# Moving w_down's preparation later in the lists of four engines of an attention and feed-forward kernel

**Profiler page.** How to read it: one execution, slowest core, us unless ns; L and a number is a source line. 1 busy time by engine, 2 the same in 40 slices (tenths; PEclk the granted TensorE clock), 3 DMA queues, 4 the chain that set the end, 5 groups by cost and what they waited for, 6 DMA issues and landing times.

```text
span 210.6 us, 4307 instructions
## 1 busy us (share of the span) xinstructions
PE 156.8 (74%) x1374; PEld 90.5 (43%) x1382; DVE 158.3 (75%) x288; ACT 134.6 (64%) x270; POOL 114.8 (55%) x290
## 2 busy tenths in 40 slices
PE   0003846929799698998989898899989977953864
PEld 0002335615455345654555464556446534422322
DVE  5778974574869599879978997998898893364381
ACT  4106255755677786788688778869777786862331
POOL 4038367028313678658676865875386266276140
PEclk9999975885999999999999999999999999997595
DMA  5935863975213430522243052315000000000000
GB/s 153 268 108 173 247 218 89 387 216 159 52 28 96 134 77 2 185 73 74 68 162 80 28 166 79 89 38 191 27 1 5 29 2 7 25 0 3 25 0 25
DMA packets 15707, 19.95 MB, mean 95 GB/s; under 512 B 2597, under 2 KB 14005, under 8 KB 14677
## 3 DMA queue, kind: packets, MB, share of 16 engines
q1 hardware_dynamic: 11397, 14.43, 22.9%
q10 hardware_dynamic: 4288, 5.24, 7.8%
HBM read 15.20 MB, written 4.19 MB: 92 GB/s over the span
## 4 chain that ended last, share of the span: by engine, by line
PE 27%; POOL 26%; DMA 12%; issue 12%; DVE 9%; ACT 6%; SPq 5%; ACTq 1%; POOLq 1%; DVEq 0%
PE psO L480 6%; POOL hw L323 5%; PE psB L464 5%; DMA w_sb<-in_L_ffn_w_down_dram 5%; PE psA L450 5%; POOL hq L1034 4%; DMA q_stack<-mt 3%; PE psG L586 3%; DVE h L869 3%; PE psG L549 3%; DVE gu L858 2%; ACT th L690 2%; SPq L360 2%; DMA k_scratch<-k_parts 2%; POOL hrms L1017 2%
## 5 line engine op out<-in xcount | busy, mean ns | idle before, releaser
L779 DVE TENSOR_REDUCE mneg<-psA 128x2 f32<-128x512 f32 x128 | 82.3, 679 | 12.4 <-PE psA L450 11.9
L620 ACT ACTIVATE probs<-psB 128x512 f32<-128x512 f32 x128 | 73.1, 596 | 18.4 <-PE psB L464 17.8
L450 PE MATMUL psA<-k_stack,q_stack 120*128 120x256 bf16 x256 | 52.4, 294 | 17.4 <-DMA q_stack<-q_scratch 17.4
L464 PE MATMUL psB<-q_stack,k_stack 128*128 128x256 bf16 x256 | 50.2, 281 | 5.3 <-DMA q_stack<-mt 3.4
L450 PEld LDWEIGHTS psA<-k_stack,q_stack 120*128 120x128 bf16 x256 | 22.8, 104 | 31.9 <-issue 24.7
L480 PE MATMUL psO<-probs,vt 128*32 128x256 f32 x512 | 35.1, 393 | 1.0 <-ACT probs L620 1.0
L464 PEld LDWEIGHTS psB<-q_stack,k_stack 128*128 128x128 bf16 x256 | 22.9, 101 | 18.0 <-ACT probs L620 5.8
L323 POOL TENSOR_TENSOR hw<-h,lnw 128x512 f32<-128x512 f32 x15 | 19.2, 1280 | 19.7 <-DVE h L869 12.0
L480 PEld LDWEIGHTS psO<-probs,vt 128*32 128x32 f32 x512 | 13.5, 110 | 13.8 <-issue 6.8
L858 DVE SCALAR_TENSOR_TENSOR gu<-th,psG 128x512 f32<-128x512 f32 x15 | 10.3, 688 | 9.2 <-ACT th L690 9.2
L690 ACT ACTIVATE th<-psG,tscale 128x512 f32<-128x512 f32 x15 | 10.3, 689 | 6.6 <-PE psG L549 6.6
(11 more groups left out here) (138 smaller groups left out, 257.5 us busy)
## 6 DMA issues: line engine op xcount, KB each, us to landing
k_stack<-k_scratch SPq DMA_DIRECT2D x21, 192.0 KB
q_stack<-q_scratch SPq DMA_DIRECT2D x21, 192.0 KB
q_scratch<-q_parts SPq DMA_DIRECT2D x24, 64.0 KB, 2.2
k_scratch<-k_parts SPq DMA_DIRECT2D x21, 64.0 KB, 2.1
w_sb<-in_L_ffn_w_gate_dram ACTq DMA_DIRECT2D x1, 1024.0 KB, 6.4
w_sb<-in_L_ffn_w_up_dram ACTq DMA_DIRECT2D x1, 1024.0 KB, 6.3
w_sb<-in_L_ffn_w_down_dram ACTq DMA_DIRECT2D x1, 1024.0 KB, 9.7
out_dram<-y_sb SPq DMA_DIRECT2D x8, 128.0 KB, 1.8
```

What stands on the lines that cost most here:

```text
L450: mm = pe.matmul(psA[n % A_BANKS][:, qt * L:(qt + 1) * L], q_stack[0:A_ROWS, t % NBUF, bh, qt * P:(qt + 1) * P], k_stack[0:A_ROWS, t % NBU ...
L464: mm = pe.matmul(psB[b % 2][:, lt * L:(lt + 1) * L], k_stack[:, t % NBUF, bh, lt * P:(lt + 1) * P], q_stack[:, t % NBUF, bh, :], start=Tru ...
L620: act.activation(probs[:, b % RING, :], psB[b % 2][:, :], ACT.Exp, scale=SCALE).then_inc(s_exp, 1)
L779: dve.tensor_reduce(mneg[:, k % MBUF, QT * (bh % HALF):QT * (bh % HALF + 1)], psA[n % A_BANKS][:, :].rearrange("p (q l) -> p q l", q=QT), ...
```

**Old kernel.**

| what | value |
| --- | --- |
| time, median of 3 runs | 211.65 us (210.22 to 212.16) |
| the profiled execution: its own time, its span | 212.44 us, 210.6 us |
| busy: TensorE, VectorE, ScalarE, GpSimd | 156.8, 158.3, 134.6, 114.8 us |
| ScalarE's exponential of one unit, mean (L620) | 0.596 us |
| ScalarE's copy of w_down's block 4 (L668) | 1.02 us |
| GpSimd's rounding of w_down (L968), from 51.24 us | 1.98 us |
| VectorE's reciprocal of w_down's mean (L788), from 48.07 us | 0.16 us |
| ScalarE's two copies to `vt` (L731), from 50.81 us | 0.45 us each |
| TensorE's granted clock, mean | 0.933 of full speed |

**Reference program.**

```python
def weight_quant(w):
    s = 1.0 / jnp.clip(jnp.mean(jnp.abs(w)), EPS, None)
    return jnp.clip(jnp.round(w * s), -1.0, 1.0) / s
...
x = x + gamma * attention(layernorm(x), ctx, ctx)      # x, ctx: (16, 64, 256), 8 heads of 8 rows
a = layernorm(x)
h = silu(bit_linear(a, w_gate)) * bit_linear(a, w_up)  # w_gate, w_up: (1024, 256)
x = x + bit_linear(rms_norm(h, ln_weight), w_down)     # w_down: (256, 1024)
```

**Modification.** Seven of the half-steps at which w_down is prepared are set later; no operation is changed. At its new place the sum stands in ScalarE's list directly ahead of the copy of the row maxima (`ACT_M`, half-step 52). GpSimd's neighbours in its list stay the same. On ScalarE, block 4's copy now stands behind the copy of the first tile's attention output (`ACT_O`, 62), and on VectorE block 5's copy now stands ahead of the first tile's normalisation (`DVE_NORM`, 66), behind its reciprocals (`DVE_DEN`, 64).

```diff
-ACT_WS, PE_W, DVE_W, POOL_WQ, DVE_WQ = (-8, 22, 44), (3, 26, 46), (3, 26, 46), (22, 28, 54), (25, 34, 58)
-WB = {28: 0, 32: 1, 36: 2, 40: 3, 60: 4, 62: 5}
+ACT_WS, PE_W, DVE_W, POOL_WQ, DVE_WQ = (-8, 22, 52), (3, 26, 54), (3, 26, 54), (22, 28, 55), (25, 34, 60)
+WB = {28: 0, 32: 1, 36: 2, 40: 3, 62: 4, 66: 5}
```

**Forecast.** The prediction took 44 to 66 us to be bound by in-order lists waiting on one another. Terms of +0.3 - 1.0 + 1.0 + 0.7, or +1.0 us, plus a quarter for a slow clock, gave 212.9 us, range 211.0 to 214.5.

**Effect.** Change in run time: +0.75%.

| | kernel before | changed kernel |
| --- | --- | --- |
| median | 212.33 us (20 runs) | 214.25 us (20 runs) |
| profiled execution: time, span | 212.44 us, 210.6 us | 212.15 us, 210.3 us |
| ratio | 1 | 1.0075, 95% interval 1.005 to 1.0099 |

The changed kernel is slower by 0.75%, or 1.6 us (0.0075 x 212.33). The profiled execution was the changed kernel's fastest, so its span says nothing of the loss; single stretches have to be compared.

A forecast was written before the change was run, and what follows sets the result against it.

The forecast's parts named there:

- the +1.0 us: First tile's chain: +0.3 (late transposes), -1.0 (TensorE ahead), +1.0 (block 4's copy), +0.7 (block 5's copy), or +1.0 us.
- the quarter of a microsecond for a slow clock: TensorE, from 53 us: waiting anew for the later sum may bring a slow-clock stretch, up to 1 us, counted a quarter.
- ScalarE meets another wait at once, for `xhat`: ScalarE's copy to `q_parts`: needs `xhat`, finished by GpSimd at 48.51 us regardless, so it starts only 0.6 us earlier.
- The moved sum fills what is won: ScalarE up to the copy to `mt`: `vt` copies 0.9, exponentials 1.2, sum 2.1 us; 53.1 against 53.25 us.
- w_down's chain has lost its slack: Behind the moved sum, through rounding and limits: block 4's transposes start at about 57.8 against 57.46 us, +0.3 us.
- The unit that TensorE is ahead: TensorE, a unit further on, leaves block 5 for later: some 1.0 us saved up to the attention output's transposes.
- Block 5's copy lands ahead of the normalisation: VectorE's copy, 0.69 us, leaves an idle stretch and lands on the path ahead of the normalisation: +0.7 us.
- The other side: Without the wait the clock stays high and the exponential behind the `vt` copies keeps its 1.9 us: 209.8 us.

**Why the prediction came true, and where its steps missed.**

The forecast was 212.9 us, 0.6% over the 211.65 us then known; measured were 214.25 us against 212.33 us for the kernel before in the same series, a ratio of 1.0075 (1.005 to 1.0099). Direction and size hold, but in part by luck: of the +1.0 us that had been added up for the chain of the first tile 0.18 us stood in the trace, and the quarter of a microsecond for a slow clock was 1.63 us, so that two errors made up for each other.

The main cause, as far as the runs show it, is in two parts. With w_down's last two blocks at their later half-steps the first tile's chain is 1.5 us longer from its last product with the values to `a_sig` (10.03 against 8.50 us). And in the changed kernel's trace TensorE's clock was at 1.2 GHz in the first feed-forward stretch, which took 9.42 us and not 7.79. The 1.35 us that the trace had won up to that product pay for only one of the two.

That the loss comes with the blocks: with the sum, total, mean and rounding moved but limits and blocks put back, the kernel took 0.9991 of the time before; with limits and blocks moved alone, 1.0094. With everything moved, but block 4 a half-step earlier (ahead of the attention output's copy in ScalarE's list) and block 5 a half-step later, it took 0.9992; with block 4 left in place and only block 5 later, 1.0037; with only block 4 earlier, 1.0003, in a wide interval of 0.9954 to 1.0053 (0.35% more by the medians of all runs). Of the two it is block 4's place that the ratios point to most clearly: its copy delays the chain by 0.84 us (10.30 against 9.46 us, in two kernels that differ by its place alone). But it isn't what makes the clock fall, since the clock fell with block 4 earlier too, and that stretch took 9.43 us there.

That the clock carries a part of the loss: with TensorE's wait ahead of the feed-forward stretch filled with matmuls nobody reads, the changed kernel took 0.9976 of the time before (0.9935 to 1.0018; 0.28% more by the medians of all runs), though both copies still lengthened the chain (10.02 us). The kernel before with the same filling took 0.9983. From VectorE's statistics of the late tiles, which nothing changed can move, to the end of the span the traces of these two take the same, 166.3 and 166.4 us, where the unfilled ones take 168.5 and 167.1. So with the clock held the change costs nothing that can be measured; whether the clock is half of the loss or nearly all of it the runs don't settle.

Point by point:
- *ScalarE meets another wait at once, for `xhat`, which ends when it ended whatever ScalarE does.* Right. From the start of the statistics that feed it to its end it took 5.02 us in both kernels, ScalarE waited 1.68 us for it, and the copy to `q_parts` started 0.59 us earlier; 0.6 was predicted. So much was left, at this place, of a wait of 2.15 us taken away.
- *The moved sum fills what is won, and the copy to `mt` comes 0.15 us earlier.* The size was off: counted from the statistics it came 1.06 us earlier (8.70 against 9.76 us). From the copy to `q_parts` on, 4.6 us had been added up, and 3.65 were measured. The row of the copies to `vt` was merged, 0.45 us for the two; the table of the kernel before and the sum took that for each. And instructions that stand back to back overlap: two exponentials of 0.596 us took 1.08. The Trainium skill, ScalarE: Activation LUTs, section What ACT_TABLE_LOAD costs, has back-to-back ACTIVATEs overlap by about 93 ns; the trace agrees, with 0.11 us for that pair (2 x 0.596 - 1.08).
- *w_down's chain has lost its slack, and block 4's transposes start 0.3 us later.* Wrong in the changed kernel's trace, by that same missized term: 0.46 us earlier (13.51 against 13.97 us from the statistics).
- *The unit that TensorE is ahead saves 1.0 us up to the attention output's transposes, and block 4's copy ahead of them costs 1.02.* Right as a sum: 3.46 us against 3.52 from the one to the other.
- *Block 5's copy lands ahead of the normalisation, +0.7 us.* Right in the trace, +0.71 us from the attention output's transposes to `x1`. But with block 4 alone put earlier, and these 0.7 us still there, the ratio was 1.0003.
- *A second slow-clock stretch from 53 us, up to 1 us, counted as a quarter.* This is the term that failed, by its size and in part by its place. In the changed kernel's trace the clock stayed up behind the wait for the later sum and fell at 70.6 us, behind a wait that the kernel before has too; that cost 1.63 us. In the traces of four other kernels with the later sum it did fall where forecast: the product with the values behind that wait took 1.94 us, against 1.07 us in the changed kernel. Three of them also have the later limits and block 4 near its new place (block 4 at 61 or 62 with block 5 at 67, and the change itself with the wait for block 4's copy filled). In these block 4's transposes started 14.7 to 14.8 us after the statistics and not 13.5, so the fall cost 1.2 to 1.3 us there.
- *The other side: the clock stays high and 1.9 us are kept.* The exponential behind the `vt` copies came 2.49 us earlier, but at the attention output's transposes 0.52 us of it were left.

The chain up to `a_sig` is 0.18 us longer in this execution (-1.35 + 1.53), not the +1.0 of the sum. In the change with the wait for block 4's copy filled, where the clock fell behind the later sum, it is 1.5 us longer than before (15.58 us to the last product with the values and 10.03 from there, against 15.61 and 8.50). So the +1.0 lies between what the higher and the lower clock make of it, and as a mean it is neither confirmed nor refuted.

What makes the clock fall in the feed-forward stretch stays open. It isn't the wait for block 4's copy: with that wait filled the clock fell all the same, and it fell with block 4 a half-step earlier, where this wait is gone. Whether the kernel before falls so in some of its executions isn't known either: only one of them has a trace, and there it didn't.

**What to carry to other kernels.**

Where engines work their lists in order, moving work out of a wait gains little if the next wait on that engine ends on another chain at its old time; look for that one first. A copy whose buffer the next stage needs should stand ahead of the copy that releases that stage: with block 4 a half-step later the ratio was 1.0075, and with it earlier 1.0003, no loss that could be measured. Add merged rows by the distance of starts, not by durations; and where TensorE waits just ahead of a stretch that it bounds, price that stretch at the lower clock too.

**What the runs showed of the hardware.**

The granted clock that a profile shows isn't always the one that the matmuls ran at. Up to 40 us all eleven traces hold the same work. The eight transposes of the second weight block, at 33.8 to 37.1 us, took 1.06 us in each of them, and those of the fourth block 0.61 us in each. But the granted clock around the second block is shown as 0.50 in five traces and as 1.00 in six. The changed kernel is one of the six, as its timeline and its stretch show:

```profile
34.10 1.06 PE L511 MATMUL psU<-ident_h,w_sb 128*128 128x128 f16 x8
```

```profile
28.00:36.00 8.00, 5.62 (x33) 4.12 (x34) 4.99 (x8) 3.97 (x8) 5.58 (x8) 1.00 0.43 130
```

So a run's mean granted clock says little of its time. Over 78 runs of the kernel before it lay between 0.927 and 0.967 of full speed, and the median time was about the same for those above 0.948 (211.93 us) and below (211.71 us). The stretches that carry the argument above are borne out by the durations of their matmuls.

When this early slow stretch ends does differ from one execution to the next. The eight transposes of the third block, the same in all kernels, took 1.06 us in four traces, 0.61 in four, and 0.72 to 0.95 in three. The Trainium skill, TensorE: Matmul & The Clock Gate, section What's actually happening, says of a kernel's start that the same kernel has different numbers of slow matmuls from run to run, and these traces show the like for a later stretch.

In the nine traces of kernels without the feed-forward filling, the fall at 70 to 76 us went with that, ahead of every changed half-step. It fell in the four where the third block's transposes took 0.61 to 0.87 us: the changed kernel, limits and blocks moved alone, the change with the wait for block 4's copy filled, and the change with block 4 a half-step earlier. In the other five they took 0.95 to 1.06 us, and it didn't fall. But all four that fell also have block 5 at 66, which only one of the other five has, so kernel and execution can't be told apart with them. Nine matmuls of 512 columns, 2.10 us, kept the clock at full speed in the kernel before and in the changed one, in traces where the third block's transposes took 0.61 us.
